# DLRM tower: packed chunks split amid the pair copies, weights split in step 1, the last step's layers behind its pairs, third layer weighted on VectorE

### What is the reference?

```python
# 2048 samples; 26 embedding tables of width 128; all float32
e = stack([tbl_f[ids[:, f]] for f in range(26)], axis=1)      # (2048, 26, 128)
T = concatenate([r_dense[:, None, :], e], axis=1)             # (2048, 27, 128)
Z = einsum('bnd,bmd->bnm', T, T)
z = Z[:, iu0, iu1]                                            # upper triangle, 351 products
h = concatenate([z, r_dense], axis=1)                         # (2048, 479)
h = maximum(h @ W_top1 + b_top1, 0)                           # 512
h = maximum(h @ W_top2 + b_top2, 0)                           # 256
y = h @ W_top3                                                # (2048, 1)
```

### What was edited?

- `REST`: chunk `rows1` 0 comes before the pair sets of the first tile. The first two sets of the second tile come between `rows1` 4 and `mlp3`.
- In the last step (`LAST_REST`) all pair sets come first, and the layers of step 6 behind them.
- The split of the packed features (`packed_high`, `packed_low`) stands amid the copies of the first tile's pair sets and not at `mlp1` 0; the packing waits on that split and not on `mlp1`.
- The layers' weights are split in step 1 and not in step 0; the ids of step 1 are loaded ahead of the weights.
- The third layer: VectorE multiplies both halves of h2 by the weights and adds them, and TensorE makes one product with a column of ones, where it made two with the weights.
- The row base comes from an integer iota of GpSimd and a ScalarE copy; the first two tables' low parts are made between the first one-hot pieces.

```diff
-    REST = (("pairs0", 0), ("pairs0", 1), ("pairs0", 2), ("rows1", 0), ("pairs0", 3), ("pairs0", 4), ("pairs0", 5),
+    REST = (("rows1", 0), ("pairs0", 0), ("pairs0", 1), ("pairs0", 2), ("pairs0", 3), ("pairs0", 4), ("pairs0", 5),
             ("rows1", 1), ("pairs0", 6), ("pairs0", 7), ("mlp1", 0), ("rows1", 2), ("mlp1", 1), ("mlp1", 2),
-            ("rows1", 3), ("mlp1", 3), ("mlp2", 0), ("rows1", 4), ("mlp3", 0)
-            ) + tuple(("pairs1", u) for u in range(8))
+            ("rows1", 3), ("mlp1", 3), ("mlp2", 0), ("rows1", 4), ("pairs1", 0), ("pairs1", 1), ("mlp3", 0)
+            ) + tuple(("pairs1", u) for u in range(2, 8))
+
+    LAST_REST = (("rows1", 0), ("pairs0", 0), ("pairs0", 1), ("pairs0", 2), ("pairs0", 3), ("rows1", 1), ("pairs0", 4),
+                 ("pairs0", 5), ("rows1", 2), ("pairs0", 6), ("pairs0", 7), ("rows1", 3), ("rows1", 4)
+                 ) + tuple(("pairs1", u) for u in range(8)
+                 ) + tuple(("mlp1", f) for f in range(4)) + (("mlp2", 0), ("mlp3", 0))
...
+    LOW_WEIGHTS_AFTER = {("rows1", 0): (0, 1), ("pairs0", 1): (2,), ("pairs0", 3): (3,), ("pairs0", 5): (4,)}
...
             def pack(k):
                 sp.wait_ge(s_products, 16 * QUAD * (k + 1))
-                wait(sp, s_m1, KH1 * k)
+                wait(sp, s_packed_lo, k)
...
+            load_ids(1, 0)
+            load_ids(1, 1)
+            load_ids(1, 2)
             for i in range(W1_PIECES):
                 sp.dma_start(w1_raw[:, i * W1_CHUNKS:(i + 1) * W1_CHUNKS],
...
             # SyncE's queue, step loop
                 if k:
                     write_step(k - 1)
-                if more:
+                if k and more:
                     load_ids(k + 1, 0)
                 if k:
                     pack(k - 1)
-                if more:
+                if k and more:
                     load_ids(k + 1, 1)
                     load_ids(k + 1, 2)
+                if more:
                     load_dense(k + 1, 0)
                     load_dense(k + 1, 1)
                 if k:
                     store_y(k - 1)
             last_pack(STEPS - 1)
...
             def mlp3(k):            # TensorE
                 if k == 0:
-                    pe.wait_ge(s_small_in, 48)
-                for kk in range(KH2):
-                    pe.wait_ge(s_h2, KH2 * k + kk + 1)
-                    mm = nc.tensor.matmul(ps_mlp[0][0:1, 0:STEP], w3_sb[:, kk:kk + 1], h2[:, kk, :],
-                                          start=(kk == 0), stop=(kk == KH2 - 1))
-                mm.then_inc(s_m3, 1)
+                    pe.wait_ge(s_ones, 1)
+                pe.wait_ge(s_h2_sum, k + 1)
+                nc.tensor.matmul(ps_mlp[0][0:1, 0:STEP], ones[:], h2[:, 0, :], start=True, stop=True).then_inc(s_m3, 1)
...
                     copy_chunk(k, kind, c)          # ScalarE, one-hot stage
+                    if k == 1 and kind == "rows0":
+                        split_high(NO + c)
...
                     elif kind == "pairs0" and n % 2 == 0:      # ScalarE
                         copy_set(k, 0, n)
+                        if k and n == 2:
+                            packed_high(k - 1)
...
                     elif kind == "mlp1":
-                        if n == 0:
-                            packed_high(k - 1)
                         mlp1(k - 1, n)
...
+            def mlp3(k):            # VectorE
+                if k == 0:
+                    dve.wait_ge(s_small_in, 48)
+                dve.wait_ge(s_h2, KH2 * (k + 1))
+                nc.vector.tensor_scalar(h2[:, 0, :], h2[:, 0, :], w3_sb[:, 0:1], None, ALU.mult).then_inc(s_h2_part, 1)
+                dve.wait_ge(s_h2_part, k + 1)
+                nc.vector.scalar_tensor_tensor(h2[:, 0, :], h2[:, 1, :], w3_sb[:, 1:2], h2[:, 0, :],
+                                               ALU.mult, ALU.add).then_inc(s_h2_sum, 1)
...
                     elif kind == "pairs0" and n % 2:           # VectorE
                         copy_set(k, 0, n)
+                        if k and n == 3:
+                            packed_low(k - 1)
...
                     elif kind == "mlp1":
-                        if n == 0:
-                            packed_low(k - 1)
                         mlp1(k - 1, n)
                         if k + 1 < STEPS:
                             onehot_piece(k + 1, n)
-                    if k == 0 and (kind, n) == ("pairs0", SETS - 1):
-                        for n in range(NO, N_SPLIT):
-                            split_low(n)
+                    elif kind == "mlp2":
+                        mlp3(k - 1)
+                    if k == 1 and (kind, n) in LOW_WEIGHTS_AFTER:
+                        for w in LOW_WEIGHTS_AFTER[(kind, n)]:
+                            split_low(NO + w)
```

More of the change, by code:

```diff
@@ L73, in bass_dlrm_tower @@
     STEP_CHUNKS = len(LATER_ORDER) + len(SECOND_ORDER)
-    REST = (("pairs0", 0), ("pairs0", 1), ("pairs0", 2), ("rows1", 0), ("pairs0", 3), ("pairs0", 4), ("pairs0", 5),
+    REST = (("rows1", 0), ("pairs0", 0), ("pairs0", 1), ("pairs0", 2), ("pairs0", 3), ("pairs0", 4), ("pairs0", 5),
             ("rows1", 1), ("pairs0", 6), ("pairs0", 7), ("mlp1", 0), ("rows1", 2), ("mlp1", 1), ("mlp1", 2),
-            ("rows1", 3), ("mlp1", 3), ("mlp2", 0), ("rows1", 4), ("mlp3", 0)
-            ) + tuple(("pairs1", u) for u in range(8))
+            ("rows1", 3), ("mlp1", 3), ("mlp2", 0), ("rows1", 4), ("pairs1", 0), ("pairs1", 1), ("mlp3", 0)
[4 more added lines that the diff above has]
+                 ) + tuple(("mlp1", f) for f in range(4)) + (("mlp2", 0), ("mlp3", 0))
+    assert sorted(REST) == sorted(LAST_REST)
     OFFSETS_AFTER = (("pairs0", 6), ("pairs1", 4), ("pairs1", 6))
+    LOW_WEIGHTS_AFTER = {("rows1", 0): (0, 1), ("pairs0", 1): (2,), ("pairs0", 3): (3,), ("pairs0", 5): (4,)}
     LAYERS = ("mlp1", "mlp2", "mlp3")
     def rest_of_step(k):
-        return tuple((kind, n) for kind, n in REST if k or kind not in LAYERS)
+        return tuple((kind, n) for kind, n in (LAST_REST if k == STEPS - 1 else REST) if k or kind not in LAYERS)
     def chunk_order(k):
@@ L155, in bass_dlrm_tower @@
         ident = sb("ident", [P, P], F32)
+        first_row = sb("first_row", [P, 1], I32)
         row_base = sb("row_base", [P, 1], F32)
@@ L175, in bass_dlrm_tower @@
         w3_sb = sb("w3_sb", [P, KH2], F32)
+        ones = sb("ones", [P, 1], F32)
         b1_sb = sb("b1_sb", [P, KH1], F32)
@@ L196, in bass_dlrm_tower @@
         s_ident = sem("ident_ready")
+        s_first_row = sem("first_row_ready")
         s_row_base = sem("row_base_ready")
@@ L231, in bass_dlrm_tower @@
         s_h2 = sem("h2_ready")
+        s_h2_part = sem("h2_first_half_weighted")
+        s_h2_sum = sem("h2_weighted_sum_ready")
+        s_ones = sem("ones_ready")
         s_m3 = sem("mlp3_in_psum")
@@ L242, in bass_dlrm_tower @@
         N_SPLIT = len(splits)
+        assert N_SPLIT - NO == ROWS_CHUNKS
         y_dram = out.rearrange("(k b) o -> k o b", b=STEP)
@@ L336, in last_pack @@
                 sp.wait_ge(s_products_pool, 16 * (QUAD // 2))
-                sp.wait_ge(s_m1, KH1 * k)
+                sp.wait_ge(s_packed_lo, k)
                 for g in range(0, GROUPS, 2):
@@ L388, in _ @@
                                     pattern=[[-1, P]], channel_multiplier=1).then_inc(s_ident, 1)
-            nc.gpsimd.iota(row_base[:], pattern=[[0, 1]], base=0, channel_multiplier=-ROWS_PER_PART,
-                           allow_small_or_imprecise_dtypes=True).then_inc(s_row_base, 1)
+            nc.gpsimd.iota(first_row[:], pattern=[[0, 1]], base=0, channel_multiplier=ROWS_PER_PART).then_inc(s_first_row, 1)
             pool.wait_ge(s_idx_first, 16)
@@ L415, in _ @@
             pool.wait_ge(s_products_pool, 16 * (QUAD // 2))
-            pool.wait_ge(s_m1, KH1 * k)
+            pool.wait_ge(s_packed_lo, k)
             for g in range(1, GROUPS, 2):
@@ L622, in _ @@
                 if k == 0:
+                    act.wait_ge(s_first_row, 1)
+                    nc.scalar.activation(row_base[:], first_row[:], ACT.Copy, scale=-1.0).then_inc(s_row_base, 1)
                     act.wait_ge(s_row_base, 1)
@@ L637, in _ @@
                         copy_set(k, 0, n)
+                        if k and n == 2:
+                            packed_high(k - 1)
                     elif kind == "pairs1" and n % 2 == 0:
                         copy_set(k, 1, n)
-                        if n == 2:
+                        if n == 2 and k + 1 < STEPS:
                             dense_high(k)
                     elif kind == "mlp1":
-                        if n == 0:
-                            packed_high(k - 1)
                         mlp1(k - 1, n)
+                        if n == KH1 - 1 and k + 1 == STEPS:
+                            dense_high(k)
                     elif kind == "mlp2":
@@ L651, in _ @@
                         row_offsets(k + 1, OFFSETS_AFTER.index((kind, n)))
-                    if k == 0 and (kind, n) == ("pairs0", SETS - 1):
```

(24 more changed lines are left out.)

### Where does the old version spend its time?

The page is one execution under the profiler, slowest core; times in us unless marked ns, Lnnn a source line. Parts: engine busy times, 40 slices in busy tenths (PEclk is TensorE's granted clock), DMA queues, the critical chain, the costliest instruction groups (busy, mean ns, idle before and its releaser), DMA issues.

```text
span 436.2 us, 8138 instructions
## 1 busy us (share of the span) xinstructions
PE 365.2 (84%) x3072; PEld 350.5 (80%) x3072; DVE 236.6 (54%) x719; ACT 220.1 (50%) x311; POOL 274.9 (63%) x285
## 2 busy tenths in 40 slices
PE   0377829988999799988999899979999899989337
PEld 0477819987998799988998789978998799889336
DVE  0699346845576456834484456836583457542211
ACT  1456643555556465464546545564565555545113
POOL 6786778777757774777657773777577773710110
PEclk9999978999999999998999899999999899999858
DMA  4999561852259523851266223972287224300310
GB/s 121 236 253 242 101 132 47 154 140 76 56 111 149 101 62 82 148 126 50 56 120 161 74 56 88 135 122 54 69 156 137 54 56 97 83 20 2 63 36 0
DMA packets 47839, 43.91 MB, mean 101 GB/s; under 512 B 29306, under 2 KB 40604, under 8 KB 47802
## 3 DMA queue, kind: packets, MB, share of 16 engines
q1 hardware_dynamic: 38809, 25.04, 30.4%
q0 software_dynamic: 8992, 18.37, 16.7%
HBM read 37.84 MB, written 5.55 MB: 99 GB/s over the span
## 4 chain that ended last, share of the span: by engine, by line
PE 75%; DMA 9%; ACT 6%; SPq 3%; issue 3%; DVE 3%; POOL 1%; DVEq 0%; ACTq 0%
PE ps_vec L441 28%; PE ps_pair L474 21%; PE ps_vec L459 7%; PE ps_mlp L480 6%; PE ps_mlp L481 5%; PE ps_mlp L482 5%; DMA tab_lo_raw<-tbl 3%; DMA rows<-tbl,idx 3%; SPq L306 2%; ACT vecs L576 2%; PE ps_mlp L527 2%; DVE packed_lo L697 2%; DMA products<-prods 2%; ACT ids_bc L566 1%; ACT feat_hi L592 1%
## 5 line engine op out<-in xcount | busy, mean ns | idle before, releaser
L403 POOL DMA_INDIRECT rows<-tbl,idx x272 | 270.3, 994 | 111.9 <-issue 73.7
L441 PE MATMUL ps_vec<-onehot,tab_hi 125*128 125x256 f32 x576 | 145.7, 292 | 22.7 <-DVE tab_lo L667 17.5
L677 DVE TENSOR_SCALAR onehot<-ids_bc 125x256 fp32r<-125x256 f32 x576 | 144.4, 313 | 27.7 <-ACT ids_bc L566 10.4
L576 ACT ACTIVATE vecs<-ps_vec 128x512 f32<-128x512 f32 (+1 forms) x104 | 107.3, 1125 | 75.1 <-PE ps_vec L441 69.0
L441 PE MATMUL ps_vec<-onehot,tab_lo 125*128 125x256 f32 x576 | 141.5, 285 | 0.0
L441 PEld LDWEIGHTS ps_vec<-onehot,tab_hi 125*128 125x128 f32 x576 | 110.9, 193 | 24.9 <-issue 21.0
L474 PEld LDWEIGHTS ps_pair<-vecs 128*107 128x107 f32 x1024 | 101.0, 177 | 14.6 <-ACT vecs L576 14.6
L474 PE MATMUL ps_pair<-vecs 128*107 128x104 f32 x1024 | 104.8, 262 | 9.3 <-ACT vecs L576 9.3
L441 PEld LDWEIGHTS ps_vec<-onehot,tab_lo 125*128 125x128 f32 x576 | 111.1, 193 | 0.0
L693 DVE COPY prods<-ps_pair 107x416 f32<-107x416 f32 x64 | 37.8, 591 | 102.1 <-PE ps_pair L474 102.1
L480 PE MATMUL ps_mlp<-feat_hi,w_hi 128*128 128x256 f32 x128 | 41.7, 326 | 28.5 <-DVE packed_lo L697 28.5
(11 more groups left out here) (35 smaller groups left out, 231.0 us busy)
## 6 DMA issues: line engine op xcount, KB each, us to landing
ids_bc<-ids_onehot SPq DMA_DIRECT2D x24, 384.0 KB, 8.4
products<-prods SPq DMA_DIRECT2D x30, 169.0 KB
rows<-tbl,idx POOLq DMA_INDIRECT x272, 4.0
tab_lo_raw<-tbl SPq DMA_DIRECT2D x9, 448.0 KB
dense_in<-dense SPq DMA_DIRECT2D x16, 64.0 KB, 1.9
w_lo_raw<-w SPq DMA_DIRECT2D x4, 256.0 KB, 5.4
packed<-products SPq DMA_DIRECT2D x8, 78.0 KB
w_lo_raw<-w SPq DMA_DIRECT2D x1, 512.0 KB, 5.8
```

The source lines that it names most:

```text
L403: nc.gpsimd.indirect_dma_start(out=rows[:, i % ROW_SLOTS, :], out_offset=None, in_=tables[f], in_offset=bass.IndirectOffsetOnAxis(ap=idx[: ...
L441: mm = nc.tensor.matmul(ps_vec[j % VEC_BANKS][:, (i % 2) * STEP:(i % 2 + 1) * STEP], tab[0:TABLE_PARTS, i, row, :], onehot[0:TABLE_PARTS, ...
L576: nc.scalar.activation(dst, src, ACT.Copy).then_inc(s_vec_act, 1)
L677: mk = nc.vector.tensor_scalar(onehot[0:TABLE_PARTS, piece % RING, r, :], row_off[0:TABLE_PARTS, i, :], float(half * HALF + r), None, ALU. ...
```

### How fast was the old version?

| | before |
|---|---|
| median of 3 runs | 439.76 us (439.38 to 441.07) |
| profiled execution: its time, its span | 438.1 us, 436.2 us |
| TensorE matmul busy | 365.2 us (84%) |
| VectorE, ScalarE, GpSimd busy | 236.6, 220.1, 274.9 us |
| chain that ended last | PE 75%, DMA 9%, ACT 6% |
| one step, from the start of its one-hot stage to the next (step 5) | about 47 us |
| mean DMA rate | 101 GB/s |

### What happened to the run time?

The kernel now needs 5.4% less time.

| | before | after |
|---|---|---|
| median, same chip | 440.41 us (439.38 to 441.63) | 416.76 us (416.08 to 417.16) |
| profiled execution: time, span | 438.1 us, 436.2 us | 417.2 us, 415.0 us |
| wait for the packed low part: total, times, longest | 28.5 us, 8, 14.5 us | 10.3 us, 1, 10.3 us |

The ratio is 0.946, with a 95% interval from 0.943 to 0.949: 5.4% faster.

The account below looks back on a forecast made before the run. The prediction took TensorE, busy 84% of the span, to bound the kernel. Its terms summed as 439.8 - 14.0 - 3.5 + 2 + 0.4 + 1 = 425.7, so 426 us, with a range of 421 to 431 us.

Parts of the forecast that it names:

- they should go: -14.0 us: TensorE's seven mid-step waits at `mlp1` 0 for the packed low part would vanish with the split moved earlier: -14.0 us.
- Pair stages: Waits of about 1.03 us beginning pair stages: `rows1` 0, 0.44 us of TensorE, would lie in eight of them: -3.5 us.
- The weights' split in step 1: In step 1 the weights' low parts would crowd VectorE among the pair copies: about +1 us.
- Third layer: Layer falls from 1.01 to about 0.5 us, but a new 0.8 to 0.9 us wait follows; six steps: +2 us.
- The last step: Step 6's layers under the 14.5 us round trip: SyncE's queue delays half the writes, other effects offset: 0 us.
- +0.4 us for the end: Behind the last layer, two VectorE operations stand ahead of the product: +0.4 us.
- The way to a slower kernel: Late packed features block pair copies; TensorE stops some 2.5 us in seven steps, 17.5 us, near 443 us; slower: chance 0.03.

### Why the time fell by more than the prediction's sum

The main cause of the gain is the new place of the split of the packed features. In the kernel before, ScalarE and VectorE made the high and the low part of these features at the first block of layer 1, and TensorE stood still for 2.12 us in each of steps 1 to 6 and for 1.30 us in step 7; now they are made amid the copies of the pair sets, some 2 us before they are needed. With this split alone put back, the kernel took 435.1 us, and its profiled span was 433.4 us against 415.0 us: 18.4 us of the 21.2 us between the spans before (436.2 us) and after.

**The step that failed: "they should go: -14.0 us".** The forecast of 426 us took the seven mid-step waits for the packed low part off at their length and at nothing more. The waits went, all seven, and they were 14.0 us long as read. But the term stopped at the wait, and the end of the waits was worth 18.4 us. The granted clock fell from 2.4 GHz to 1.2 GHz behind some of them, and the products behind it ran at half speed. In step 3 of the kernel before, TensorE waited 2.12 us, until 198.33 us, and in step 7 it waited 1.30 us (timeline: start us, us, engine, line, what, idle before and releaser):

```profile
198.33 0.36 PE L480 MATMUL ps_mlp<-feat_hi,w_hi 128*128 128x256 f32 x1 [2.12 <-DVE packed_lo L697]
...
389.75 0.36 PE L480 MATMUL ps_mlp<-feat_hi,w_hi 128*128 128x256 f32 x1 [1.30 <-DVE packed_lo L697]
```

Behind the wait of step 3, each line below is one microsecond (bounds, length, busy time and matmuls, granted clock, DMA share, GB/s):

```profile
197.00:198.00 1.00, 0.00 (x0) 1.00 0.24 66
198.00:199.00 1.00, 0.67 (x5) 0.97 0.25 66
199.00:200.00 1.00, 1.00 (x7) 0.50 0.25 66
...
201.00:202.00 1.00, 1.00 (x6) 0.50 0.26 66
202.00:203.00 1.00, 1.00 (x9) 0.83 0.22 66
```

Seven matmuls in a microsecond, where it makes 11 at the full clock, for some 3 us. Such a step took about 1.55 us more, 48.4 us in place of 46.8 us, and the profile before had three of them. The same wait of 2.12 us in steps 1, 2 and 5 brought no fall, nor did the shorter one of step 7, so the cost comes in some steps and not in others. The three other traces with these waits unfilled (the split put back alone, and the two with a changed start) have three falls each, in other steps. Why one step and not the next has it is not shown. The page of before did show it, in the granted clock of its 40 slices:

```profile
PEclk9999978999999999998999899999999899999858
```

The three lone digits of 8 in the middle, at about 200, 245 and 340 us, are these falls. That the idleness caused it was shown by filling the waits of the kernel before with 16 useless products each: the three steps went to 46.8 to 47.1 us at full clock, 4.6 us together, and the kernel took 435.1 us against 437.8 us. The Trainium skill, page "TensorE: Matmul & The Clock Gate", Part 1, says that the default state is the throttled one and that activity releases the throttle, and names two levels, 1.2 and 2.4 GHz. The trace agrees on the levels: its stretches are at 1.00 and 0.50, and the 0.97 and 0.83 above are microseconds in which it changed.

**The start was left out: -2.1 us more.** The forecast gave the start 0.44 us (one `rows1` 0 chunk placed in a wait), and it became 2.56 us shorter. The change's list of loads was not priced: two of the three loads of step 1's ids now run before the last gathers of step 0 and not beside them, and the gather that TensorE waited for last landed 10.1 us after its issue in place of 13.8 us, at 59.56 in place of 62.70 us. The pairs behind it took 8.7 us in place of 8.2 us, with more of them at half clock, which gave 0.6 us of it back. Moving the weights' split alone, in the kernel before, left that landing at 14.4 us, step 1 at 74.7 us and the time at 437.9 us against 437.8 us; with the loads reordered too the kernel took 434.2 us against 439.0 us, and step 1 started at 72.5 us, 2.2 us earlier than with the split moved alone and 0.9 us earlier than in the kernel before. What makes up the rest of the start's gain is open.

**Pair stages: right.** `rows1` 0 ahead of the first pair set was to hide 0.44 us of a 1.05 us wait. In each of steps 3 to 7 of the kernel after 0.59 us of it are left.

**The weights' split in step 1: about the 1 us forecast.** Steps 1 and 2 fell by 1.55 us each, where step 5 fell by 2.03 us, so the two together are 1.0 us behind it. In step 1 TensorE waited 0.73 us ahead of the first pairs, where later steps have 0.59 us, and 0.42 us in layer 1. What held step 2 back, whose 0.5 us lie in its one-hot stage, is open.

**Third layer: right in sign, a little too mild.** A net loss of 0.3 us per step was forecast. Before, 1.01 us of the layer stood where 0.92 us of waiting and 0.52 us of product stand now, 0.43 us more. Step 5, which had the full clock in both kernels, sums it up: 2.12 us of wait and 0.46 us at the pairs gone, 0.43 us lost, which gives 2.15 us, and 2.03 us were measured. The forecast's parts give 2.1 us.

**The last step: right in what holds it back, 1 us too mild in size.** The pairs of step 7 now come ahead of the layers of step 6, and this was said to bring nothing, as the store of y of step 6 holds SyncE's writes of the last products back. These writes started at 389.2 us, 10.5 us after GpSimd's. Step 7 up to them got 0.6 us longer, the part behind them 3.0 us shorter, because only two writes were left to land (3.44 us against 6.70 us): -2.4 us. The forecast has -2.0 us for the split, -0.4 us for `rows1` 0, +0.4 us for the end and nothing for the order, -2.0 us in all. But the wait that the split ended in this step was 1.30 us and not 2.0 us, so the order and the shorter writes brought about 1 us where nothing was forecast. With the store moved behind the last packing, the kernel took 409.1 us, which is about 7 us less than the kernel after (416.8 us, and 416.2 us in a run of its own; profiled spans 407.5 against 415.0 us). So the place in the queue was what held these writes back.

**The way to a slower kernel** that the forecast named was that the packed features land too late and block the copies. They did not: in steps 1 to 6 neither ScalarE nor VectorE waited for them, and VectorE's only wait for the high part is the one behind the last round trip, 11.1 us.

Added up for the spans: 14.1 us forecast, 4.7 us of clock and 2.1 us of the start give 20.9 us, and 21.2 us were measured. The medians differ by 23.7 us. Most of the 2.5 us between the two is the choice of the execution: the profiled one of the kernel before took 438.1 us, 2.3 us less than the median. Whether the other executions had more falls of the clock was seen in no trace of them; the mean granted clocks of the kernel before in the runs beside the experiments, which range from 0.946 at 442.1 us to 0.965 at 437.2 us, point that way.

### What carries over to other kernels?

A wait of TensorE costs its length and, in some of its occurrences, what the clock loses behind it; compare like steps of one run by their length and their granted clock before a wait is priced, and take steps that differ at an equal wait as the sign. An operand's preparation belongs ahead of the last work that does not need it, on engines that wait there anyway. Before the order of work on one engine is changed so that it hides a round trip, follow the queue that starts the round trip: here one store of 0.23 us, waiting for the work that was to be hidden, cost about 7 us.

### What did the runs show of the hardware that was not expected?

The granted clock fell to half behind waits of 2.12 us, for some 3 us, in three of six like steps, and 16 products of no use in the wait kept it up. In the kernel before, an indirect gather landed 13.8 us after its issue while the loads of the ids (384 KB each, three of them, broadcast to 128 partitions) ran beside it, though all queues together moved only 15 to 130 GB/s (46 to 58 us, in slices of 0.4 us). In the kernel after, with two of these loads earlier, it was 10.1 us, although 1.5 MB of weights then came at up to 390 GB/s in the same stretch. In the kernel before with only the weights' split and the loads moved, one gather still took 13.1 us, so the length of a landing is not explained by these loads alone. GpSimd's issue of a gather took up to 1.82 us beside the splits of the weights on ScalarE and VectorE, and 0.94 us without them. The Trainium skill, page "SBUF — State Buffer", section "SBUF: two separate sides", says that VectorE and GpSimd share a pair of ports and that whichever operation gets it first blocks the other. The longer issues fit that, though no run moved VectorE's splits alone; with both moved the time stayed at 437.9 us against 437.8 us.
